# Mask products of the maxima pass as two 64-row products instead of one 128-row product

### Which function is being tuned?

```python
qkv = jnp.einsum('bhce,ef->bhcf', xh, Wqkv) + bqkv
q, k, v = jnp.split(qkv, 3, axis=-1)
att = jnp.einsum('bhqe,bhke->bhqk', q, k) / jnp.sqrt(jnp.float32(he))
mask = jnp.tril(jnp.ones((c, c), dtype=att.dtype), k=-1)
att = jax.nn.softmax(att * mask, axis=-1)
out = jnp.einsum('bhqk,bhke->bhqe', att, v)
```

### Which lines change?

The mask product of a unit becomes two, one for partitions 0 to 63 and one for 64 to 127 of operands and bank alike, each with a 64 by 64 piece of the identity. The semaphore is raised once, by the second.

```diff
                 if live(b):
-                    m = (pe.matmul(alpha_bank, lhsT=ident_bf[:], rhs=mask_bf[:].rearrange("p a b -> p (a b)"), start=False, stop=True,
-                                   skip_group_check=True) if kind == 0 else
-                         pe.matmul(alpha_bank.rearrange("p (c n) -> p c n", c=2)[:, :, P:S], lhsT=ident_bf[:], rhs=mask_bf[:, 0:2, :],
-                                   start=False, stop=True, skip_group_check=True))
+                    for q0 in (0, P // 2):
+                        rows = slice(q0, q0 + P // 2)
+                        if kind == 0:
+                            m = pe.matmul(ps[rows, bank_of(b, u), :], lhsT=ident_bf[rows, rows], rhs=mask_bf[rows].rearrange("p a b -> p (a b)"),
+                                          start=False, stop=True, skip_group_check=True)
+                        else:
+                            m = pe.matmul(ps[rows, bank_of(b, u), :].rearrange("p (c n) -> p c n", c=2)[:, :, P:S], lhsT=ident_bf[rows, rows],
+                                          rhs=mask_bf[rows, 0:2, :], start=False, stop=True, skip_group_check=True)
                     m.then_inc(s["alpha_ps"], 1)
```

### What did one profiled run look like?

How to read it: one execution, slowest core, us unless ns; L and a number is a source line. 1 busy time by engine, 2 the same in 40 slices (tenths; PEclk the granted TensorE clock), 3 DMA queues, 4 the chain that set the end, 5 groups by cost and what they waited for, 6 DMA issues and landing times.

```text
span 714.0 us, 17281 instructions
## 1 busy us (share of the span) xinstructions
PE 639.6 (90%) x5504; PEld 492.5 (69%) x5504; DVE 425.7 (60%) x1166; ACT 474.7 (66%) x1106; POOL 463.0 (65%) x780
## 2 busy tenths in 40 slices
PE   2687799998999999999999999899999479999994
PEld 1244467776777767777777777677878458888883
DVE  1356656777687776877768777774555523333337
ACT  4234667878778787787877878668776136666650
POOL 4625546668778787787877978758656406666660
PEclk9998999999999999999999999999999899999998
DMA  4833434452533525345352453502222323333129
GB/s 140 185 94 77 115 110 119 117 157 58 162 81 117 154 75 162 74 123 151 83 159 54 143 151 69 164 13 100 93 63 72 76 67 94 88 90 88 53 67 310
DMA packets 65111, 77.95 MB, mean 109 GB/s; under 512 B 9314, under 2 KB 50679, under 8 KB 64896
## 3 DMA queue, kind: packets, MB, share of 16 engines
q1 hardware_dynamic: 60672, 68.39, 35.2%
q0 software_dynamic: 4352, 8.47, 3.9%
HBM read 54.30 MB, written 22.64 MB: 108 GB/s over the span
## 4 chain that ended last, share of the span: by engine, by line
PE 37%; POOL 29%; issue 17%; DMA 7%; SPq 4%; DVE 3%; ACT 3%; POOLq 0%; ACTq 0%; DVEq 0%
PE banks L323 7%; POOL prob L2165 6%; POOL sorted_rows L2190 5%; PE banks L345 4%; PE banks L1053 4%; PE banks L792 3%; POOL rstd L2076 3%; POOL info_lo L2154 3%; DMA k_stack<-parts 2%; PE banks L334 2%; DMA qst<-q_parts 2%; PE banks L1015 2%; POOL parts L2105 2%; POOL qk_r L2103 2%; PE banks L1035 2%
## 5 line engine op out<-in xcount | busy, mean ns | idle before, releaser
L1447 ACT ACTIVATE prob<-banks 128x512 f32<-128x512 f32 x192 | 114.3, 599 | 56.5 <-PE banks L795 55.0
L2165 POOL TENSOR_SCALAR_AFFINE_SELECT prob<-prob 128x256 f32<-128x256 f32 (+1 forms) x192 | 91.9, 501 | 60.0 <-ACT prob L1447 59.6
L1714 DVE TENSOR_REDUCE mx<-banks 128x2 f32<-128x512 f32 x128 | 87.1, 681 | 29.8 <-PE banks L802 29.1
L1053 PE MATMUL banks<-info,xprobT 128*128 128x128 f32 (+1 forms) x832 | 103.9, 275 | 0.9 <-issue 0.7
L1053 PEld LDWEIGHTS banks<-info,xprobT 128*128 128x128 f32 (+1 forms) x832 | 100.4, 192 | 2.6 <-issue 1.1
L792 PE MATMUL banks<-kst,qst 48*128 48x128 bf16 (+1 forms) x512 | 78.6, 256 | 17.9 <-DMA qst<-q_parts 6.5
L1745 DVE TENSOR_REDUCE xmax<-banks 128x1 f32<-128x896 f32 x64 | 63.0, 985 | 27.8 <-PE banks L1015 20.0
L2190 POOL DMA_INDIRECT sorted_rows<-row,place x64 | 64.4, 1007 | 22.9 <-issue 18.3
L795 PE MATMUL banks<-qst,kst 51*128 51x128 bf16 (+1 forms) x512 | 75.6, 250 | 0.1
L1710 DVE TENSOR_REDUCE mx<-banks 128x4 f32<-128x512 f32 x64 | 44.1, 690 | 50.6 <-PE banks L800 50.6
L1335 ACT COPY xprobT<-banks 128x512 f32<-128x512 f32 (+2 forms) x128 | 64.9, 507 | 8.7 <-PE banks L1035 7.8
(11 more groups left out here) (192 smaller groups left out, 1626.8 us busy)
## 6 DMA issues: line engine op xcount, KB each, us to landing
infoT<-in_ctxT SPq DMA_DIRECT2D x16, 800.5 KB, 5.5
info<-in_ctx SPq DMA_DIRECT2D x16, 448.0 KB, 3.7
kst<-k_stack SPq DMA_DIRECT2D x32, 192.0 KB
info<-in_ctx SPq DMA_DIRECT2D x16, 320.0 KB
q_parts<-parts SPq DMA_DIRECT2D x32, 96.0 KB, 2.3
k_stack<-parts SPq DMA_DIRECT2D x32, 96.0 KB, 2.3
qst<-q_parts SPq DMA_DIRECT2D x32, 96.0 KB
infoT<-sorted_rows SPq DMA_DIRECT2D x36, 65.0 KB
```

The source lines that it names most:

```text
L1053: mm = pe.matmul(ps[:, V_BANK, u * P:(u + 1) * P], lhsT=xprobT[hf][0:w, m - blocks[0], :], rhs=info[0:w, m, :], start=(m == blocks[0]), st ...
L1447: act.activation(prob[n % 2][:, kind * 512:(kind + 1) * 512], ps[:, gamma_bank_of(b, v), :], ACT.Exp, scale=SCALE).then_inc(s["p_exp"], 1)
L1714: dve.tensor_reduce(mx[:, 1, h:h + 2, 0], bank.rearrange("p (c n) -> p c n", c=2), AX.X, ALU.max).then_inc(s["alpha_max"], 1)
L2165: pool.affine_select(out=w, in_=w, compare_op=ALU.is_gt, fill=0.0, base=0, pattern=[[0, 4 if kind == 2 else 2], [1, P]], channel_multiplie ...
```

### How long did it take before?

| what | value |
|---|---|
| time, median of 3 | 714.22 us (714.01 to 714.70) |
| profiled execution, its own time | 716.09 us |
| span of its instructions | 714.0 us |
| PE busy | 639.6 us, 90% of the span |
| PE weight loads busy | 492.5 us, 69% |
| ScalarE, GpSimd, VectorE busy | 474.7, 463.0, 425.7 us |
| mask products | 192, first of L802 at 29.9 us, last at 474.6 us |

### What did the forecast say?

TensorE was taken to bound the kernel: 192 x 0.08 adds 15 us there, perhaps 18 with exposed weight loads; part is hidden, leaving 13 us on the end. Forecast 727 us, range 713.3 to 735.

### Did it help?

The kernel now needs 2.4% more time.

With the change the kernel takes 731.75 us (median; 725.69 to 735.74), and the kernel before took 714.16 us in the same comparison. The ratio is 1.0245, with a 95% interval of 1.0208 to 1.0281: slower by 2.1 to 2.8%, or about 17.6 us. Both kernels vary from run to run by about 1% each way.

The account below looks back on a forecast made before the run.

Parts of the forecast that it names:

- TensorE is the resource closest to its limit, so a longer stream lengthens the kernel.: Between 220 and 320 us TensorE is busy 97.20 of 100 us, so lengthening its instruction stream should lengthen the kernel.
- Two changes of shape around each mask instead of one.: At all 192 mask products, score to mask and mask to full each change shape; one extra 0.08 us each, 15 us.
- The halves run side by side.: The two 64 by 64 mask products overlap and cost no extra streaming; one after the other would add 27 us.
- A change of shape costs 0.08 us.: Going from 64-row scores to the 128-row mask takes 0.20 us against 0.12 to the next product: about 0.08 us.
- exposed loads of the small mask products themselves: If the smaller weight loads at the masks are exposed too, TensorE's added time is perhaps 18 us instead of 15.
- The first batches hide part.: In the first batches TensorE has some room and hides part of its added time, leaving 13 us on the end.
- 15 us on TensorE with 13 on the end: Over 192 masks at 0.08 us TensorE gains 15 us of work, of which 13 us lengthen the kernel.

### Why was the prediction right, and which term was too small?

**The main cause, shown.** Writing the mask as two 64 by 64 products gives TensorE a second change of array shape around the mask in eleven units of twelve: it went from the 64-row scores to the full-shape mask and on to full-shape products, and now goes from scores to a 64 by 64 shape and from there to the full one. Behind the mask the next product starts 0.23 us after it instead of 0.12 (256 columns), and 0.33 instead of 0.23 (512 columns). Most of the products that follow then lose 0.05 to 0.10 us more, because their weights are loaded later. TensorE was busy for 97 of 100 us between 220 and 320 us before the change, and the longer stream lengthened the kernel from 714.2 to 731.8 us. With two mask products in the full shape, which has as many instructions but not the extra change of shape, it took 709.0 us against 713.0 for the kernel before. With the mask split into two products of 64 output columns and all rows, which has the extra change of shape again, it took 732.1.

**"TensorE is the resource closest to its limit, so a longer stream lengthens the kernel."** Right. The median step of the pipeline grew from 29.8 to 31.3 us, and the last mask product starts at 494.2 us instead of 474.6; with two full-shape mask products it started at 471.1. The chain that ended last does not show it: TensorE holds 75% of it in the changed kernel and 37% before, but 74% too with two full-shape products, at 709.0 us.

**"Two changes of shape around each mask instead of one."** Right for eleven units of twelve. The trace has its own control in the twelfth, unit 7, whose mask stands directly ahead of the value products of 32 output rows, where a change of shape was due anyway. The timeline of PE before:

```profile
316.14 0.28 PE L802 MATMUL banks<-mask_bf,ident_bf 128*128 128x256 bf16 x1
316.36 0.64 PE L832 MATMUL banks<-prob,vaug 128*32 128x256 f32 x8
```

and after:

```profile
329.61 0.30 PE L806 MATMUL banks<-mask_bf,ident_bf 64*64 64x256 bf16 x2
329.83 0.64 PE L836 MATMUL banks<-prob,vaug 128*32 128x256 f32 x8
```

0.22 us both times: here the change costs nothing. The prediction charged this unit too.

**"The halves run side by side."** Right. Behind a 512-column mask the next product starts 0.33 us later, where 0.23 us was the gap before; a second half that streamed by itself would have added 0.21 us and not 0.11. In the changed kernel:

```profile
321.21 0.40 PE L803 MATMUL banks<-mask_bf,ident_bf 64*64 64x512 bf16 x2
321.54 0.44 PE L902 MATMUL banks<-cst,xn 128*128 128x128 f32 x2
321.81 0.38 PE L907 MATMUL banks<-cst,xn 128*128 128x128 f32 x2
```

and before:

```profile
308.25 0.39 PE L800 MATMUL banks<-mask_bf,ident_bf 128*128 128x512 bf16 x1
308.48 0.38 PE L898 MATMUL banks<-cst,xn 128*128 128x128 f32 x2
308.70 0.38 PE L903 MATMUL banks<-cst,xn 128*128 128x128 f32 x2
```

And with one of the two 64 by 64 products left out, the next product still starts 0.23 us behind a 256-column mask. For 256 columns alone, a second half in series (0.11 us) and a change of shape (0.11 us) cannot be told apart; the 512-column units and this run tell them apart.

**"A change of shape costs 0.08 us."** This is the term that was mis-sized. The 0.08 was read from the gap ahead of the mask; the one behind it grew by 0.11 us. And there is a second part: the weight load of the next product no longer hides. The prediction allowed 3 us for exposed loads of the small mask products themselves, which is not where the time went. In the lines above, the first pair behind the 512-column mask takes 0.27 us to the next (L902 to L907), where it took 0.22. The weight loads (PEld) show why. Before:

```profile
303.72 0.10 PEld L802 LDWEIGHTS banks<-mask_bf,ident_bf 128*128 128x128 bf16 x1 [0.21 <-issue]
303.74 0.36 PEld L1035 LDWEIGHTS banks<-cst,xprob 128*128 128x128 f32 x3
```

after:

```profile
316.31 0.11 PEld L806 LDWEIGHTS banks<-mask_bf,ident_bf 64*64 64x64 bf16 x2 [0.21 <-issue]
316.54 0.31 PEld L1039 LDWEIGHTS banks<-cst,xprob 128*128 128x128 f32 x3
```

Before, the load for the next product began 0.02 us behind the mask, while the mask streamed. Now it begins 0.23 us behind, in the same moment as its product. The kernel with two full-shape mask products lies between: there the load begins with the second of them, 0.07 us behind the first. The loads and products behind the mask of unit 5 show what that is worth. Before:

```profile
252.67 0.30 PEld L939 LDWEIGHTS banks<-xn1T,wq_sb 128*128 128x128 f32 x2
252.77 0.60 PE L939 MATMUL banks<-xn1T,wq_sb 128*128 128x256 f32 x2
```

with two full-shape mask products:

```profile
251.54 0.30 PEld L942 LDWEIGHTS banks<-xn1T,wq_sb 128*128 128x128 f32 x2
251.60 0.65 PE L942 MATMUL banks<-xn1T,wq_sb 128*128 128x256 f32 x2
```

and after:

```profile
263.03 0.30 PEld L943 LDWEIGHTS banks<-xn1T,wq_sb 128*128 128x128 f32 x2
263.03 0.70 PE L943 MATMUL banks<-xn1T,wq_sb 128*128 128x256 f32 x2
```

The load leads its product by 0.10, 0.05 and 0.00 us, and from the first product of the pair to the second it takes 0.22, 0.27 and 0.32 us (medians over the full steps). What the load loses in lead the stream loses in time, and it does so at 0.05 us even where no shape changed. So this part of the price is the load.

From the start of the mask to the second group behind it, medians over all steps, the twelve units lose 0.12 us where the next product is bf16 (ranks), 0.16 where the weight load of the next product takes 0.14 us, 0.20 to 0.21 where it takes 0.19, and 0.01 at unit 7: 2.0 us for twelve units, or 0.17 us each, twice the 0.08 that was put in.

The Trainium skill, TensorEngine Tiling (Array Packing), Key Properties, says that a change of tiling mode, not merely of tile, drains the engine; the trace agrees, with 0.23 us behind a 256-column mask where the shape changes and 0.12 where it does not. The same page of the Trainium skill, Gotcha 2: Feature Incompatibilities, rules out the fast weight load with column tiling; here the mask's load took 0.103 us in the 64 by 64 shape and 0.096 in the full one, which is too little to matter.

**"The first batches hide part."** Half wrong: every later step hides part too. The waits of PE over the first 500 us, before:

```profile
PE banks L792 <- DMA qst<-q_parts: 6.5, 4, 3.0
PE banks L792 <- DVE mx L1714: 4.7, 13, 0.4
PE banks L792 <- ACT prob L1447: 2.3, 4, 1.4
```

and after:

```profile
PE banks L792 <- DVE mx L1718: 2.4, 12, 0.2
PE banks L792 <- DMA qst<-q_parts: 1.8, 2, 1.0
PE banks L792 <- ACT prob L1451: 1.0, 3, 0.4
```

Each line gives us in total, times, and the longest. 13.5 us of waits became 5.2, and about two thirds of what went stood later than the first 100 us: TensorE comes later, and what it waited for is ready. Two waits that come back step after step shrank. Ahead of the scores of unit 5 TensorE waited 0.36 us for VectorE's reduction of an earlier unit, and now 0.20:

```profile
252.33 0.28 PE L792 MATMUL banks<-kst,qst 48*128 48x256 bf16 x1 [0.36 <-DVE mx L1714]
262.48 0.28 PE L792 MATMUL banks<-kst,qst 48*128 48x256 bf16 x1 [0.20 <-DVE mx L1718]
```

The first line is from before, the second from after. And from the rank products behind unit 11 to the cross scores it took 0.26 to 0.29 us in most steps, in which VectorE's `q_lo` came late; now it takes 0.03. These two give back about 0.4 us a step, so a step of twelve units grew from 29.8 to 31.3 us (medians), 1.5 us and not the 2.0 that the products lost. The first three steps together grew by 3.0 us and the twelve behind them by 15.4, so the start hides somewhat more for each step, but not most. The two misses pull in opposite directions, a price twice as high and more of it absorbed. That 15 us on TensorE with 13 on the end came close to the 17.6 measured is in part luck.

**What stays open.** The last mask product came 19.6 us later, and the span grew by 16.4: behind it the changed kernel was 3.2 us quicker. The granted clock between 475 and 560 us was 0.97 before and 1.00 after, in one execution each; whether that is the cause was not tried. Nor is it known why two full-shape mask products gained 0.6% (interval 0.25 to 1.0%), with steps of the same length; the rows give no sign that the products themselves became cheaper.

### What carries over to other kernels?

Where small tiles stand inside a stream of full-array products, count the changes of array shape and not the products: each cost about 0.11 us here, and 0.05 to 0.10 more when the next product was a 4-byte one whose weights had loaded while the one before streamed. Splitting a product into halves that run side by side wins nothing here, since each half still streams all the columns (0.23 us to the next product with one half and with two), and it pays one more change unless a neighbour has the same shape. To find the price before running, compare starts, not durations, on both sides of an existing change of shape, behind it as well as ahead of it, and look up whether the next weight load was hidden.

### What did the runs show of the hardware?

- From 64 by 64, or from 128 by 64, to the full shape the gap was the same, 0.23 us behind a 256-column product, against 0.12 us within one shape; from 64 by 128 it was 0.20 to 0.21. Within the full shape 256 more columns cost 0.11 us (0.12 behind 256 columns, 0.23 behind 512), at the upper clock of 2.4 GHz (granted 1.00 in this stretch).
- A product of the same shape as the 64-row scores could follow them in 0.10 us where another shape took 0.20.
- A second 64 by 64 product in the other rows and columns of the array cost no time that the trace shows: 0.23 us with one and with two.
- Two products of 128 columns within the full shape took the stream no longer than one of 256 (0.12 us), but the weight load behind them began 0.05 us later, and the next pair of 4-byte products with a load of 0.19 us lost that 0.05.
- Within the full shape the next weight load began 0.01 to 0.02 us behind the start of the product before it; across a change of shape it began 0.23 us behind, with its own product.
